# Choosing each expert's tokens: scores turned so that a partition holds one expert and tile, row counts from the comparisons, one product per round

## What was changed

The scores are turned once at the start of the stage by two transposes, so that a partition holds one expert and one of 8 tiles, with 256 scores of it in its row (two tiles side by side). The candidates are then one number per partition; each comparison is a tensor_scalar of 128x256 that also adds up its marks (`accum_out`), and one product of 3 columns with a constant matrix `own_expert` adds the counts of the 8 partitions of an expert. After the rounds the found values are spread over 128 columns, turned back by a transpose, and read from PSUM by the rest of the stage, which stays as it was but for the product of the marks above the value, now 16 columns wide where it was 48. `own_expert` adds 128 columns to the page of weights loaded at the start.

```diff
-        self.cand, self.bits = [mem(3, NE) for _ in range(2)]
-
-        self.reached = mem(2, 4, NE)
-        self.ge = mem(3 * NT * NE // 2).bitcast(BF16).rearrange("p (j t e) -> p j t e", j=3, t=NT)
+        self.cand, self.bits = mem(3), mem(3)
+
+        self.reached = mem(2, 4)
+        self.turned = mem(2 * P)
+        self.marks = mem(3 * P).bitcast(BF16).rearrange("p (j c) -> p j c", j=3)
+        self.count = mem(2).bitcast(BF16)
+        self.same = mem(P // 2).bitcast(BF16)
+        self.low = mem(P)
+        self.ge = mem(NT * NE // 2).bitcast(BF16).rearrange("p (t e) -> p t e", t=NT)
...
     def tensor(self, pe):
         k, nc, b = self.k, self.k.nc, self.k.bank
-        for r in range(self.ROUNDS + 1):
+        scores = self.sc.rearrange("p t e -> p (t e)")
+        for i in range(2):
+            ins = nc.tensor.transpose(b[4][:, i * P:(i + 1) * P], scores[:, i * P:(i + 1) * P], k.w("ident"))
+        ins.then_inc(k.sem("scores_turned"), 1)
+        for r in range(self.ROUNDS):
             pe.wait_ge(k.sem("counted"), r + 1)
-            for t in range(NT):
-                ins = nc.tensor.matmul(b[r % 2][:, 0:3 * NE].rearrange("p (j e) -> p j e", j=3), self.ones,
-                                       self.ge[:, :, t, :], start=(t == 0), stop=(t == NT - 1))
-            ins.then_inc(k.sem("total"), 1)
+            nc.tensor.matmul(b[r % 2][:, 0:3], self.same, self.count[:, 0:3], start=True, stop=True)\
+                .then_inc(k.sem("total"), 1)
+        pe.wait_ge(k.sem("low_found"), 1)
+        nc.tensor.transpose(b[5][:, 0:P], self.low, k.w("ident")).then_inc(k.sem("low_turned"), 1)
+        pe.wait_ge(k.sem("counted"), self.ROUNDS + 1)
+        for t in range(NT):
+            ins = nc.tensor.matmul(b[self.ROUNDS % 2][:, 0:NE], self.ones, self.ge[:, t, :],
+                                   start=(t == 0), stop=(t == NT - 1))
+        ins.then_inc(k.sem("total"), 1)
...
+        own.did(nc.vector.tensor_copy(self.same, k.w("own_expert")))
...
+        dve.wait_ge(k.sem("scores_turned"), 1)
+        own.did(nc.vector.tensor_copy(self.turned, b[4][:, 0:2 * P]))
         for r in range(self.ROUNDS):
-            low = self.reached[:, r % 2, 3, :].bitcast(I32)
-            own.step(nc.vector.tensor_tensor(cand, bits, low.unsqueeze(1).to_broadcast([P, 3, NE]), ALU.bitwise_or))
+            low = self.reached[:, r % 2, 3:4].bitcast(I32)
+            own.step(nc.vector.tensor_tensor(cand, bits, low.to_broadcast([P, 3]), ALU.bitwise_or))
             for j in range(3):
-                ins = nc.vector.tensor_tensor(self.ge[:, j], self.sc,
-                                              self.cand[:, j].unsqueeze(1).to_broadcast([P, NT, NE]), ALU.is_ge)
+                ins = nc.vector.tensor_scalar(self.marks[:, j], self.turned, self.cand[:, j:j + 1], None, ALU.is_ge,
+                                              ALU.add, accum_out=self.count[:, j:j + 1])
             ins.then_inc(k.sem("counted"), 1)
             own.did(nc.vector.tensor_scalar(bits, bits, 2, None, ALU.logical_shift_right))
             dve.wait_ge(k.sem("total"), r + 1)
 
-            own.step(nc.vector.scalar_tensor_tensor(self.reached[:, r % 2, 0:3, :],
-                                                    b[r % 2][:, 0:3 * NE].rearrange("p (j e) -> p j e", j=3),
-                                                    float(CAP), self.cand, ALU.is_ge, ALU.mult))
-            own.step(nc.vector.tensor_reduce(self.reached[:, 1 - r % 2, 3, :],
-                                             self.reached[:, r % 2].rearrange("p j e -> p e j"), AX.X, ALU.max))
-        low = self.reached[:, self.ROUNDS % 2, 3, :]
+            own.step(nc.vector.scalar_tensor_tensor(self.reached[:, r % 2, 0:3], b[r % 2][:, 0:3], float(CAP),
+                                                    self.cand, ALU.is_ge, ALU.mult))
+            own.step(nc.vector.tensor_reduce(self.reached[:, 1 - r % 2, 3:4], self.reached[:, r % 2], AX.X, ALU.max))
+        nc.vector.tensor_copy(self.low, self.reached[:, self.ROUNDS % 2, 3:4].to_broadcast([P, P]))\
+            .then_inc(k.sem("low_found"), 1)
+        dve.wait_ge(k.sem("low_turned"), 1)
+        low = b[5][:, 0:NE]
...
-        nc.vector.tensor_copy(self.ge[:, 0], self.gt).then_inc(k.sem("counted"), 1)
+        nc.vector.tensor_copy(self.ge, self.gt).then_inc(k.sem("counted"), 1)
...
+        "own_expert": (np.arange(P)[:, None] % NE == np.arange(P)[None, :] % NE).astype(np.float32),
```

More of the change, by code:

```diff
@@ L2057, in vector @@
         own.did(nc.vector.tensor_copy(self.below, k.w("below_")))
-        own.did(nc.vector.memset(self.reached[:, 0, 3, :], 0.0))
+        own.did(nc.vector.tensor_copy(self.same, k.w("own_expert")))
+        own.did(nc.vector.memset(self.reached[:, 0, 3:4], 0.0))
         cand, bits = [v.bitcast(I32) for v in (self.cand, self.bits)]
         for j in range(3):
-            own.step(nc.vector.memset(bits[:, j], (j + 1) << (2 * self.ROUNDS - 2)))
+            own.step(nc.vector.memset(bits[:, j:j + 1], (j + 1) << (2 * self.ROUNDS - 2)))
+        dve.wait_ge(k.sem("scores_turned"), 1)
+        own.did(nc.vector.tensor_copy(self.turned, b[4][:, 0:2 * P]))
         for r in range(self.ROUNDS):
-            low = self.reached[:, r % 2, 3, :].bitcast(I32)
-            own.step(nc.vector.tensor_tensor(cand, bits, low.unsqueeze(1).to_broadcast([P, 3, NE]), ALU.bitwise_or))
+            low = self.reached[:, r % 2, 3:4].bitcast(I32)
+            own.step(nc.vector.tensor_tensor(cand, bits, low.to_broadcast([P, 3]), ALU.bitwise_or))
             for j in range(3):
-                ins = nc.vector.tensor_tensor(self.ge[:, j], self.sc,
-                                              self.cand[:, j].unsqueeze(1).to_broadcast([P, NT, NE]), ALU.is_ge)
+                ins = nc.vector.tensor_scalar(self.marks[:, j], self.turned, self.cand[:, j:j + 1], None, ALU.is_ge,
+                                              ALU.add, accum_out=self.count[:, j:j + 1])
             ins.then_inc(k.sem("counted"), 1)
```

## What the kernel has to compute

```python
def _L0_ffn_ref(hidden_states, gate_w, Wg, Wu, Wd, Sg, Su, Sd):
    E, F_C = 16, 2.0
    ...
    C = int(T * F_C / E)                      # 256 of 2048 tokens
    flat_x = hidden_states.reshape(T, d)
    scores = jax.nn.softmax(flat_x @ gate_w.T, axis=-1).T
    topk_weight, topk_idx = jax.lax.top_k(scores, C)
    xg = flat_x[topk_idx]
    ...                                       # the experts' products
    flat_out = jnp.zeros_like(flat_x).at[topk_idx.reshape(-1)].add(eo.reshape(-1, d))
    ...

x = x + 0.5 * _L0_ffn_ref(_layernorm(x), ...)
x = x + _L0_attn_ref(_layernorm(x), ...)
x = x + 0.5 * _L0_ffn_ref(_layernorm(x), ...)
...                                           # layers 1, 2 and 3
```

## The kernel as it stood

| | us |
|---|---|
| time before, median of 3 runs | 3589.75 (3582.25 to 3594.79) |
| the profiled execution: time | 3598.44 |
| the profiled execution: span | 3596.6 |
| first pass through Choose, first comparison to end of last step | 74.43 to 123.98 |
| TensorE busy in the whole span | 2678.6 (74%) |
| VectorE busy in the whole span | 1743.9 (48%) |
| granted TensorE clock, mean of the span | 0.843 |
| granted TensorE clock, 74 to 116 us | 0.50 |

### Profiler output for the unedited kernel

How to read it: one execution, slowest core, us unless ns; L and a number is a source line. 1 busy time by engine, 2 the same in 40 slices (tenths; PEclk the granted TensorE clock), 3 DMA queues, 4 the chain that set the end, 5 groups by cost and what they waited for, 6 DMA issues and landing times.

```text
span 3596.6 us, 50885 instructions
## 1 busy us (share of the span) xinstructions
PE 2678.6 (74%) x20193; PEld 1861.0 (52%) x20264; DVE 1743.9 (48%) x4571; ACT 1167.5 (32%) x2054; POOL 470.1 (13%) x484
## 2 busy tenths in 40 slices
PE   4573767486588679868897887687879768888768
PEld 3462545374256446545664554465546445655445
DVE  3525455623845357554434655554266555432542
ACT  1124544021422235234142622423344243233243
POOL 0261111062401003010100210110012011000000
PEclk7686888688798689979699899887989979799879
DMA  4250000162010000000001010000100000000000
GB/s 141 72 120 12 0 0 2 34 196 72 0 36 2 21 18 18 18 1 2 2 1 42 1 36 1 1 2 1 34 9 27 10 1 2 1 7 1 1 1 4
DMA packets 41080, 85.16 MB, mean 24 GB/s; under 512 B 3824, under 2 KB 29424, under 8 KB 40304
## 3 DMA queue, kind: packets, MB, share of 16 engines
q1 hardware_dynamic: 29584, 73.07, 6.0%
q0 software_dynamic: 11264, 8.92, 1.7%
HBM read 72.28 MB, written 10.75 MB: 23 GB/s over the span
## 4 chain that ended last, share of the span: by engine, by line
PE 55%; DVE 18%; issue 10%; ACT 7%; DMA 4%; POOL 4%; POOLq 1%; SPq 1%; DVEq 1%; ACTq 0%; another core or an unknown queue 0%
PE bank L538 10%; PE bank L525 10%; PE bank L527 3%; DMA between<-arena,route_index 2%; POOL between L2230 2%; PE bank L2492 1%; PE bank L468 1%; PE bank L1138 1%; PE bank L3260 1%; ACT arena L1588 1%; PE bank L471 1%; PE bank L1499 1%; PE bank L2766 1%; PE bank L3224 1%; PE bank L3242 1%
## 5 line engine op out<-in xcount | busy, mean ns | idle before, releaser
L538 PEld LDWEIGHTS bank<-weights_page,arena 128*128 128x128 f32 x2048 | 274.6, 196 | 143.0 <-issue 117.6
L459 POOL TENSOR_TENSOR arena<-arena,weights_sb 128x4 f32<-128x4 f32 x56 | 56.5, 1010 | 1844.7 <-DVE arena L445 1596.7
L538 PE MATMUL bank<-weights_page,arena 128*128 128x128 f32 x2048 | 276.3, 279 | 13.9 <-ACT arena L563 13.9
L525 PE MATMUL bank<-nT_beside,weights_page 128*128 128x512 f32 x512 | 277.5, 628 | 5.4 <-DVE arena L662 4.3
L563 ACT ACTIVATE arena<-bank,weights_sb 128x512 f32<-128x512 f32 x288 | 195.7, 686 | 235.8 <-PE bank L525 235.6
L468 PE MATMUL bank<-ident_bf 128*128 128x256 bf16 x720 | 110.8, 325 | 116.4 <-SPq L124 92.2
L584 DVE SCALAR_TENSOR_TENSOR arena<-bank,weights_sb,arena 128x512 f32<-128x512 f32 x128 | 96.0, 750 | 170.5 <-ACT arena L568 170.5
L538 PEld LDWEIGHTS bank<-arena 128*128 128x128 f32 x1024 | 132.6, 191 | 68.1 <-issue 49.8
L709 DVE SCALAR_TENSOR_TENSOR x_second<-bank,arena,x_second 128x128 f32<-128x128 f32 x256 | 72.0, 343 | 194.8 <-PE bank L538 192.0
L568 ACT ACTIVATE arena<-bank,weights_sb 128x512 f32<-128x512 f32 x128 | 87.9, 686 | 212.4 <-PE bank L527 212.2
L468 PEld LDWEIGHTS bank<-ident_bf 128*128 128x128 bf16 x720 | 81.2, 116 | 142.7 <-issue 122.5
(11 more groups left out here) (567 smaller groups left out, 5941.8 us busy)
## 6 DMA issues: line engine op xcount, KB each, us to landing
arena<-L_experts SPq DMA_DIRECT2D x32, 768.0 KB, 4.5
arena<-weights_L1f SPq DMA_DIRECT2D x32, 768.0 KB, 4.5
weights_sb<-weights_resident SPq DMA_DIRECT2D x7, 619.5 KB, 7.6
weights_page<-weights_L3f SPq DMA_DIRECT2D x4, 1024.0 KB, 9.1
n_and_scores<-arena SPq DMA_DIRECT2D x2, 1152.0 KB, 5.5
weights_page<-weights_first SPq DMA_DIRECT2D x3, 727.5 KB, 7.7
between<-arena SPq DMA_DIRECT2D x8, 256.0 KB, 2.3
x_next<-between SPq DMA_DIRECT2D x6, 256.0 KB, 4.0
```

Source lines behind the costliest of these rows:

```text
L525: ins = nc.tensor.matmul(k.bank[u % 2][:, :], self.first(u), self.src[:, :], start=True, stop=True)
L538: ins = nc.tensor.matmul(out, self.h[u % 2][:, t * P:(t + 1) * P], self.down(u), start=(i == 0 and t == 0), stop=last and not self.extra, ...
```

## Measured

Faster: a run takes 0.65% less time than it did.

The changed kernel takes 3567.6 us, median of 12 runs (3554.98 to 3577.39), beside 3592.28 us (3579.62 to 3602.27, 12 runs) for the kernel before. The ratio is 0.9935, with a 95% interval from 0.9921 to 0.9949: 23 us less, 18 to 28 by the interval. The profiled execution has a span of 3574.3 us against 3596.6, at the same mean granted clock, 0.843.

What follows compares the result with a forecast made beforehand. The prediction took the changed stage to be bound by one unoverlapped VectorE-TensorE chain per round: 0.59 us less each, 17.6 over thirty, against 3 us of additions, makes 14.6 us less, 3575 us, range 3559 to 3587.

Steps and rivals of the forecast that it cites:

- Nothing overlaps a round: In the search rounds, one chain VectorE to TensorE and back: every nanosecond taken off a 2.79 us round comes off the end.
- TensorE's part: Products of a round: one of three columns takes about 0.17 us, with hand-overs 0.26 in place of 0.97.
- The three small steps: VectorE, from a round's products to the next comparison: 0.17 us each on 3 or 4 elements, 0.6 in place of 0.82.
- The comparisons: VectorE in each round: reading each sum costs about 0.08 us beyond the 0.36 spacing, so 1.35 us in place of 1.10.
- The way to a slower kernel: Sum reads cost 0.2 us, each comparison 0.65, round back at 2.8, kernel 3593 us; slower by over 0.3%: chance 0.05.
- 3 us for the additions: Both passes: copy out of PSUM about 0.45 and spread, transpose, hand-overs about 0.8 per pass, with the larger load at start.
- The sum of 14.6 us: Whole kernel: 17.6 us less over thirty rounds, against 3 us of additions, giving 14.6 us less, 3575 us.

## Afterwards

### Why the prediction was right, and where it fell short

The main cause of the measured outcome is the shorter round. Before, a round of the search took 2.79 us in one chain of VectorE and TensorE; now it takes 2.15. Over thirty rounds that is 19 us, less 2 us for what the two passes add, so 17.0 of the 23 us measured: each pass took 51.05 us from barrier to barrier before and 42.6 after, in all four profiled kernels whose rounds had one product in the chain.

- **Nothing overlaps a round, so what it loses comes off the end.** Right. Both passes lost 8.5 us, and the kernel lost more than their sum.
- **TensorE's part: one product for sixteen, 0.26 us with hand-overs for 0.97.** Right after the change: the product takes 0.19 us. The 0.97 was 0.1 too much, as 1.10, 0.97 and 0.82 make 2.89 and not 2.79; the sum didn't suffer, as it was taken from the whole round. But "sixteen products" was only part of the reason. With sixteen products of 3 columns in place of one, the round took 2.56 us and the products 0.58, so fifteen products are worth 0.39 us and the width, 3 columns for 48, another 0.24.
- **The three small steps: 0.6 for 0.82 us.** Right, 0.61.
- **The comparisons: 1.35 for 1.10 us.** They take 1.29 us (100.90 to 102.19), so the size was about right, but made up otherwise. A comparison that adds up its marks starts the next one 0.40 us later, where it was 0.34 and not the 0.36 of the prediction, and the read of the sum takes 86 ns, which the next comparison hides. I had booked 0.08 us of each read as visible; only the last one is. That the total came near is in part luck.
- **The way to a slower kernel**, a read of 0.2 us after each comparison on an emptied pipeline, did not happen: the next comparison starts at the same time as the read.
- **3 us for the additions, the larger load among them.** Too much: 2.0 us. The copy out of PSUM and the spread and turn cost about what was said, the narrower products after the rounds give 0.22 us per pass back, and the runs resolve no cost of the load: with the larger page alone the kernel took 3591.72 us beside 3590.45 (ratio 1.0006, 0.9991 to 1.002).
- **The sum of 14.6 us, which was to be the whole effect.** Its mechanism was right and its size short: the passes gave 17.0 us, 1.4 more by the rounds (0.635 us each and not 0.59) and 1.0 by the smaller additions. The step that failed is the silent one, that the rest of the kernel stays as it is. The loop over the groups is entered again twice by a jump back. Before, TensorE ran 5 of 24 warm-up products there and then stood still for 4.8 us with nothing to wait for, and the stage took 63.1 us; after, it takes 59.0: 8.2 us for both times, in the profiled executions. The change took 444 products out of TensorE's instruction stream ahead of the loop and so moved the loop's head.

That last reason is shown by the place of the stop, in both directions. With eight products added to the kernel before, the stop vanished and the stage took 58.6 and 58.8 us. With 58 added to the changed kernel, chosen so that the loop's head lay 4 instructions off its old place in pieces of 256, the stop came back after product 7, 4.3 us long, and the stage took 67.1 and 62.9 (the first with a lower clock as well). Neither the amount of TensorE's work nor its clock is behind it: fifteen products per round in the idle time of TensorE left the passes at 42.6 us and the kernel no slower (3557.36 us). The granted clock in the rounds was 0.50, the level of 1.2 GHz, before and after, and the 24 warm-up products end 4.2 us later with the stop (14.0 us after the barrier and 9.8), which is all of the 4.0 us that the stage is longer. The Trainium skill, in "Runtime: NRT & Kernel Launch", section "Instruction fetch mechanics", says that each engine's instructions are refilled in blocks of 16 KiB, 256 instructions, ahead of their execution, and that a taken branch to a target outside the window forces a fetch first; the traces agree with the 256, as the loop's head moved by 772 instructions, three times 256 and 4, and the stop by 4, and put 4.3 to 4.8 us on the stop when it comes after 5 or 7 products. The fetches themselves stand in the traces' DMA records: 155 instruction transfers of 16,384 bytes on one queue in the kernel before, about one for every 256 of the 40,457 products and weight loads. At the loop's head one ends 2.4 to 3.1 us after the barrier, ahead of the first product, and the next only 8.3 to 9.2 us after it, in every kernel. Where there is a stop, TensorE goes on 1.3 to 1.6 us after that second transfer has ended; times below are us after the barrier:

| kernel, time round the loop | products ahead of the stop | second transfer | TensorE goes on |
|---|---|---|---|
| before, second | 5 | 7.30 to 8.32 | 9.94 |
| before, third | 5 | 7.94 to 8.90 | 10.37 |
| before with 8 products more, second | no stop | 7.56 to 8.56 | |
| changed, second | no stop | 8.23 to 9.12 | |
| changed with 58 products more, second | 7 | 8.10 to 9.05 | 10.48 |
| changed with 58 products more, third | 7 | 7.52 to 8.63 | 9.97 |
| changed with 420 products in its idle time, second | 29 | 7.84 to 8.87 | 10.23 |

So TensorE stood still for the next piece of its instructions wherever it had run through the piece at hand before the transfer came.

Single timed comparisons don't resolve the 8 us. The changed kernel was at 0.9935 and 0.9915 of the kernel before, with the stop put back at 0.9958, as it should be; but the kernel before without the stop was at 0.9997 (0.9975 to 1.0019) where 0.998 was due. All 128 timed runs together do. A least-squares estimate with a level for each of the three groups of runs taken together, and one term each for the changed rounds, for the fifteen products put back and for the stop, gives 18.4 us (± 3.5, 95%) less, 12.9 (± 5.6) more and 7.4 (± 3.5) more; the traces say 17.0, 12 and 8.2. It takes for granted that the three add up.

What is not settled: one more stage, ahead of the loop, took 43.1 us in the kernel before and 43.2 in the one with only the larger page, and 39.9 to 40.3 in the six others, the kernel before with eight more products among them. So it is not the changed rounds that shorten it, and in part of the runs it is counted with the stop in the estimate above. In the kernel before, its six products of 512 columns ran for 4.49 us, in the changed one for 2.84, at a granted clock of 1.00; the windows around them read so, first the kernel before, then the changed one (columns: stretch, its length, busy time and count of PE, PEld, DVE, ACT and POOL, granted clock, DMA share, GB/s):

```profile
1068.00:1076.00 8.00, 6.44 (x19) 3.31 (x18) 3.65 (x8) 2.58 (x5) 0.42 (x1) 0.79 0.00 0
```

```profile
1053.00:1059.00 6.00, 4.83 (x21) 2.53 (x19) 2.29 (x6) 1.87 (x4) 0.80 (x1) 1.00 0.00 1
```

Why the clock fell there in one and not in the other I didn't test. Other stages moved both ways between executions (two of them took 66 to 68 us or 72 to 73, with and without the change), so two profiled spans say less about a change of 20 us than the stages that they are made of.

### What to carry to other kernels

In a chain of short steps between two engines, count instructions and the width of each before elements: putting one number per partition where there were 48 made the products and the small steps cheaper, and paid for slower comparisons. An operation that also hands out its sum is cheap when independent ones follow it, as its read hides behind the next. And when code ahead of a loop grows or shrinks, compare the first stage behind the jump back in both traces before explaining a gain by the code that was changed: here about a third of it came from where the loop's head fell in TensorE's stream, and in the trace eight idle products ahead of the loop removed the stop without the change, though the timed runs of that kernel alone don't show the gain (ratio 0.9997, 0.9975 to 1.0019).

### What the runs showed of the hardware

The cost of the comparison with its sum, from the table of groups of the changed kernel (75 to 118 us; busy time, mean ns of one, idle time before):

```profile
L2083 DVE TENSOR_SCALAR_CACHE_REDUCE arena<-arena 128x256 bf16<-128x256 f32 x45 | 19.2, 476 | 0.5
L2083 DVE DVE_READ_ACCUMULATOR arena<-arena 128x1 bf16 x45 | 3.9, 86 | 0.0
L2054 PE MATMUL bank<-arena 128*128 128x3 bf16 x15 | 2.8, 187 | 29.7 <-DVE arena L2083 29.7
```

It takes 476 ns, while a plain tensor_scalar of the same size took 288 in the kernel before; the sum is read in 86 ns, less than half of ScalarE's 201.

- A jump back to the loop's head left TensorE idle for 7.1 to 7.9 us between its last product ahead of the jump and its first behind it, the barriers among it, with no releaser, in every kernel. A second stop of 4.3 to 4.8 us followed where the loop's head lay a few instructions ahead of a fixed mark in the stream: after 5 products in the kernel before, and after 7 in the changed kernel with 58 products put back. That one has 386 products, 772 instructions, less than the kernel before ahead of the loop, and its stop comes 4 instructions later: 768, or a part of it such as 256, is the distance of the marks. The instruction transfers, one of 16,384 bytes for about every 261 products and weight loads, speak for 256. With 24 products less than before the stop came 24 products later, and lasted 0.32 us only.
- Wherever the stop came, after 5, 7 or 29 products, TensorE went on 9.9 to 10.5 us after the barrier at the loop's head. That is 1.3 to 1.6 us after the end of an instruction transfer of 16,384 bytes, which ended 8.3 to 9.2 us after the barrier in the kernels without a stop too. So the stop costs less the farther the mark lies behind the loop's head.
- Sixteen products of 3 columns took 0.58 us at the lower clock level, 1.2 GHz, sixteen of 16 columns 0.60, and sixteen of 48 columns 0.82: up to 16 the columns cost next to nothing.
